# Graph network of four layers in float32: natural squares of the adjacency by pairs in 4 KB runs, six of them swapped in place, and a bank for the last features

**Profile.** One profiled execution on the slowest core, in us unless ns is written; L12 is line 12 of the kernel. 1 busy time (PEld: TensorE's weight loads), 2 busy tenths in 40 slices (PEclk: granted clock), 3 DMA queues, 4 the chain that ended last, 5 costly groups with the idle time before them and its releaser, 6 DMA issues.

```text
span 1041.8 us, 11917 instructions
## 1 busy us (share of the span) xinstructions
PE 927.4 (89%) x4290; PEld 457.8 (44%) x4290; DVE 485.1 (47%) x1313; ACT 261.8 (25%) x709; POOL 74.6 (7%) x88
## 2 busy tenths in 40 slices
PE   5999999998999999898788899999999999999600
PEld 4565665665665434333223353444444444334300
DVE  6786856666531535435256433342124211455545
ACT  3676655554544412211000130000000000000000
POOL 4000000000000000000000010111102200000173
PEclk9999999999999999999999999999999999999855
DMA  9999999999999999999999999999989998995012
GB/s 308 398 417 419 420 421 420 422 422 420 423 420 403 375 393 400 408 412 391 387 387 406 409 418 421 421 388 348 349 294 361 368 353 318 372 422 211 17 37 44
DMA packets 99599, 375.64 MB, mean 361 GB/s; under 512 B 19344, under 2 KB 19408, under 8 KB 71760
## 3 DMA queue, kind: packets, MB, share of 16 engines
q1 hardware_dynamic: 86352, 297.81, 73.7%
q10 hardware_dynamic: 9216, 67.11, 15.3%
q0 software_dynamic: 3968, 9.90, 2.9%
HBM read 305.59 MB, written 69.21 MB: 360 GB/s over the span
## 4 chain that ended last, share of the span: by engine, by line
PE 77%; DMA 13%; POOL 3%; DVE 3%; issue 3%; ACT 0%; SPq 0%; POOLq 0%; DVEq 0%; ACTq 0%
PE pe_far L776 28%; PE pe_near L779 18%; DMA arena<-in_adj_dram 13%; PE pe_turn L749 10%; PE pe_rows L857 4%; POOL vectors L722 3%; PE pe_more L749 3%; PE pe_far L779 2%; PE pe_far L821 2%; PE pe_more L821 2%; PE pe_turn L801 2%; PE pe_near L801 2%; PE pe_flip L850 1%; PE pe_rows L1026 1%; PE pe_turn L938 1%
## 5 line engine op out<-in xcount | busy, mean ns | idle before, releaser
L776 PE MATMUL pe_far<-arena,vectors 128*128 128x512 f32 x672 | 296.9, 595 | 0.6 <-DVE vectors L1580 0.5
L779 PE MATMUL pe_near<-arena,vectors 128*64 128x512 f32 x880 | 212.3, 608 | 7.6 <-ACT half_sums L1135 5.0
L776 PEld LDWEIGHTS pe_far<-arena,vectors 128*128 128x128 f32 x672 | 124.9, 191 | 143.3 <-issue 142.3
L1313 DVE MAX8 top<-arena 128x8 f32<-128x512 f32 x256 | 158.3, 681 | 61.7 <-DMA arena<-in_adj_dram 58.4
L1110 ACT ACTIVATE arena<-pe_turn 128x512 f32<-128x512 f32 x240 | 137.1, 595 | 138.2 <-PE pe_turn L749 137.0
L749 PE MATMUL pe_turn<-ident,arena 128*128 128x128 f32 x960 | 124.6, 281 | 16.9 <-issue 9.6
L749 PEld LDWEIGHTS pe_turn<-ident,arena 128*128 128x128 f32 x960 | 109.3, 144 | 59.0 <-issue 47.6
L779 PEld LDWEIGHTS pe_near<-arena,vectors 128*64 128x64 f32 x880 | 56.1, 137 | 111.2 <-issue 84.0
L712 POOL DMA_INDIRECT pulled_sums<-in_adj_dram,cut_no_u x32 | 30.5, 952 | 793.0 <-DVE vectors L1305 586.6
L1567 DVE TENSOR_TENSOR sums<-pe_far,sums 64x512 f32<-64x512 f32 x14 | 9.6, 683 | 150.4 <-PE pe_far L776 150.4
L833 PE MATMUL pe_turn<-arena,vectors 128*64 128x512 f32 x224 | 54.0, 603 | 14.0 <-DMA arena<-in_adj_dram 13.9
(11 more groups left out here) (180 smaller groups left out, 679.5 us busy)
## 6 DMA issues: line engine op xcount, KB each, us to landing
arena<-turned_scratch SPq DMA_DIRECT2D x153, 1024.0 KB, 10.2
arena<-in_adj_dram SPq DMA_DIRECT2D x128, 1024.0 KB, 18.3
turned_scratch<-arena ACTq DMA_DIRECT2D x64, 1024.0 KB, 8.4
vectors<-in_x_dram SPq DMA_DIRECT2D x8, 128.0 KB, 14.1
feats_scratch<-below SPq DMA_DIRECT2D x8, 128.0 KB, 3.0
out_dram<-shared SPq DMA_DIRECT2D x4, 256.0 KB, 2.6
pulled_sums<-in_adj_dram,cut_no_u POOLq DMA_INDIRECT x32, 7.9
vectors<-feats_scratch,neighbour_u POOLq DMA_INDIRECT x32, 2.4
```

What stands on the lines that cost most here:

```text
L776: ins = pe.matmul(bank[:, :], vectors[:, k * PB + b, slot:slot + 2, :].rearrange("p a f -> p (a f)"), tile, start=(first and b == 0), stop ...
L779: ins = pe.matmul(bank[side(b), :], vectors[:, k * PB + b, slot, :], tile, start=(first and b < 2), stop=(last and b >= 2))
L1313: ins = dve.max(top8[:, m, :], lying(square, m))
```

**Starting point.**

- median of 3 runs: 1041.7 us
- profiled execution, its own time: 1043.66 us
- its span: 1041.8 us
- PE busy: 927.4 us (89%)
- DVE busy: 485.1 us (47%)
- DMA share, slices 2 to 35 of 40: 0.8 to 0.9 and more
- chain that ended last: PE 77%, DMA 13%, POOL 3%, DVE 3%
- loads from the input, of the turned scratch: 128 and 153, 1 MB each
- stores to the scratch: 64, 1 MB each

**Reference program.**

```python
N, F = 4096, 64                       # adj: 4096 x 4096 float32, 64 MB; x: 4096 x 64
# layer 0, two hops:   x = tanh(concat([adj @ x, x]) @ W[k])
# layer 1:             deg = adj.sum(axis=0) + 1; z = rsqrt(deg)[:, None] * (x @ W)
#                      relu(rsqrt(deg)[:, None] * (adj.T @ z + z) + b)
# layer 2 (Chebyshev): t0 = x, t1 = adj @ x, t2 = 2 adj @ t1 - t0, t3 = 2 adj @ t2 - t1
#                      sum of t_k @ weight[k]
# layer 3 (attention): softmax(leaky_relu(a_self + a_neigh) - 1e10 * (1 - adj)) @ feats, 8 heads, relu
# each layer:          x = layernorm(x + layer(x))
```

**Change tried.**

- Natural squares in rows 0 to 7 of the upper triangle are read for the pulls in pairs of columns (2c, 2c + 1), two halves of 256 rows and 1 MB each, with runs of 4 KB; before, squares of 512 x 512 with runs of 2 KB. For odd rows the pair holds the square left of the diagonal too. Column panels of the lower triangle are read in the same pairs. Pulls then take 40 tiles (36 before), columns 24 (28 before).
- The twelve squares that the second hop transposes again are now whole pairs: columns 4 to 7 of rows 0 and 1, 6 and 7 of rows 2 and 3.
- For below, the squares of rows 2 to 4 in column panels 0 and 1 (six) are swapped in place; before, rows 1 to 7 of column panel 0 (seven). The scratch is read once more, 154 tiles.
- All column pulls come before the first below item; y2 is normalised in the order 6, 5, 4, 3, 2, 1, 0, 7.
- The last panel's features are written to a PSUM bank of their own.
- The seed of the inverse root takes one VectorE operation instead of two.
- In the first hop, the first four squares of row 0 are single loads (two before).

```diff
+AGAIN = {0: (2, 3), 1: (2, 3), 2: (3,), 3: (3,)}
 def is_early(i, k):
-    return i > 3 or (k - i) % 2 == 0
+    return k // 2 not in AGAIN.get(i, ())
...
-def column_pulls(k):
-    return [(COLUMN, k, r) for r in range(k + 1, PANELS)]
+def column_pulls(c):
+    return [(COLUMN, c, r) for r in range(PANELS - 1, 2 * c + 1, -1)]
...
-    seq += column_pulls(6) + column_pulls(5) + column_pulls(4) + pulls(ROW_ORDER[HOP2][-1])
-    seq += column_pulls(3) + column_pulls(2) + column_pulls(1) + belows(6) + belows(5) + belows(4)
-    seq += column_pulls(0) + belows(3) + belows(2) + belows(1) + belows(0)
+    seq += column_pulls(2) + column_pulls(1)[:-1] + pulls(ROW_ORDER[HOP2][-1]) + column_pulls(1)[-1:]
+    seq += column_pulls(0) + belows(6) + belows(5) + belows(4) + belows(3) + belows(2) + belows(1) + belows(0)
...
 def is_paired(stage, i, k):
-    return stage == HOP1 and (i > 0 or k > 1)
+    return stage == HOP1 and (i > 0 or k > 3) or stage == HOP2 and is_again(i, k)
+HELD_TO = 5
+def is_swapped(k, r):
+    return k < 2 and 1 < r < HELD_TO
+SWAPS = [(k, r) for k in (1, 0) for r in range(2, HELD_TO)]
+Y2_ORDER = (6, 5, 4, 3, 2, 1, 0, 7)
...
     if is_paired(*item):
-        return [(HOP1, i, c // 2, half) for half in range(2)]
+        return halves(HOP1 if stage == HOP1 else PULL, i, c // 2)
     if stage == PULL:
-        return [(HOP2 if is_again(i, k) else PULL, i, k) for k in pair(i, c)]
+        return halves(PULL, i, c)
+    if stage == COLUMN:
+        return halves(COLUMN, c, i)
     if stage == BELOW:
-        return [(BELOW, i, r) if i else (COLUMN, i, r) for r in pair(i + 1, c)]
+        return [load for r in pair(i + 1, c)
+                for load in (halves(COLUMN, r, i // 2) if is_swapped(i, r) else [(BELOW, i, r)])]
...
+        def feats_bank(i):
+            if i == ROW_ORDER[CHEB3][-1]:
+                return pe_turn[0][:, :].rearrange("p (b n) -> p b n", b=PB)
+            return pe_rows
...
-            def pull_column(k):
-                pe.wait_ge(evacuated, PB * len(TURN_LIST))
-                need(pe, column_taken, PANELS - 2 - k - 1)
-                for square in column_pulls(k):
-                    r = square[2]
-                    have(square)
+            def pull_column(items):
+                for item in items:
+                    _, c, r = item
...
+                    for load in loads_of(item):
+                        have(load)
                     for m in range(PB):
-                        ins = pe.matmul(bank_of(square)[side(m), :], z[:, r * PB + m, :], slot_of(SLOT[square])[:, m, :],
-                                        start=(r == k + 1 and m < 2), stop=(r == PANELS - 1 and m >= 2))
+                        for k in pair(0, c):
+                            ins = pe.matmul(bank_of(item)[side(k), :], z[:, r * PB + m, :], lying((COLUMN, r, k), m),
+                                            start=(r == PANELS - 1 and m == 0), stop=(r == 2 * c + 2 and m == PB - 1))
                     ins.then_inc(pulled, 1)
...
-            pull_column(6)
-            pull_column(5)
-            pull_column(4)
+            pull_column(column_pulls(2))
+            pull_column(column_pulls(1)[:-1])
             pull_row(ROW_ORDER[HOP2][-1])
-            pulled_rows(7)
-            pull_column(3)
+            pull_column(column_pulls(1)[-1:])
             pulled_rows(6)
-            pull_column(2)
+            pull_column(column_pulls(0)[:1])
             pulled_rows(5)
-            pull_column(1)
+            pull_column(column_pulls(0)[1:3])
             pulled_rows(4)
+            pull_column(column_pulls(0)[3:5])
+            pulled_rows(3)
+            pull_column(column_pulls(0)[5:])
             below_rows(6)
-            pulled_rows(3)
             below_rows(5)
             pulled_rows(2)
             below_rows(4)
-            pull_column(0)
+            swap(0)
             pulled_rows(1)
-            swap(1)
-            below_rows(3, (2, 3))
+            below_rows(3, (1, 2))
             pulled_rows(0)
-            below_rows(2, (4, 5, 6))
-            below_rows(1, (7,))
+            below_rows(2, (3, 4, 5))
+            pulled_rows(7)
+            below_rows(1)
             below_rows(0)
...
             def feats_of(i):
-                next_rows(("feats", i))
+                if i == ROW_ORDER[CHEB3][-1]:
+                    pe.wait_ge(rows_taken, ROWS_NO["f3", i] + 1)
+                else:
+                    next_rows(("feats", i))
...
             def inverse_root(y, v_in, t):
-                link(dve.tensor_scalar(t.bitcast(U32), v_in.bitcast(U32), 1, None, ALU.logical_shift_right))
-                link(dve.tensor_scalar(y.bitcast(I32), t.bitcast(I32), -1.0, float(0x5F3759DF), ALU.mult, ALU.add))
+                link(dve.tensor_scalar(y.bitcast(I32), v_in.bitcast(I32), -0.5, float(0x5F3759DF), ALU.mult, ALU.add))
```

More of the change, by code:

```diff
@@ L44 @@
 W_H1A, W_H1X, W_H2A, W_H2X, W_GCN, W_C0, W_C1, W_C2, W_C3, W_GAT = range(10)
-S_H1, S_H2, S_GCN, S_ONE, S_C3 = range(5)
+S_H1, S_H2, S_ONE, S_C3 = range(4)
 S_EVEN, S_ODD, S_C2 = range(3)
@@ L173, in last_scan @@
 def last_scan(load):
-    if len(load) == 4:
+    if len(load) == 4 and load[0] == HOP1:
         return max(SCAN_NO[HOP1, load[1], k] for k in (2 * load[2], 2 * load[2] + 1))
@@ L189, in loads_of, with halves @@
     if is_paired(*item):
-        return [(HOP1, i, c // 2, half) for half in range(2)]
+        return halves(HOP1 if stage == HOP1 else PULL, i, c // 2)
     if stage == PULL:
-        return [(HOP2 if is_again(i, k) else PULL, i, k) for k in pair(i, c)]
+        return halves(PULL, i, c)
+    if stage == COLUMN:
+        return halves(COLUMN, c, i)
     if stage == BELOW:
-        return [(BELOW, i, r) if i else (COLUMN, i, r) for r in pair(i + 1, c)]
+        return [load for r in pair(i + 1, c)
+                for load in (halves(COLUMN, r, i // 2) if is_swapped(i, r) else [(BELOW, i, r)])]
     return [item]
+def halves(stage, i, c):
+    return [(stage, i, c, half) for half in range(2)]
 def load_times():
@@ L326, in bank_order @@
     rows.append(("hop2", ROW_ORDER[HOP2][-1]))
-    rows += [("pulled", k) for k in range(PANELS - 1, -1, -1)]
+    rows += [("pulled", k) for k in Y2_ORDER]
     for i in ROW_ORDER[CHEB1]:
@@ L545, in lying @@
         def lying(square, m):
-            if not is_paired(*square):
+            stage, i, k = square
+            if (stage, i, k) in SLOT:
                 return slot_of(SLOT[square])[:, m, :]
-            _, i, k = square
-            start = SLOT[HOP1, i, k // 2, m // 2] * TILE + (2 * (m % 2) + k % 2) * PANEL
+            start = SLOT[PULL if stage == HOP2 else stage, i, k // 2, m // 2] * TILE + (2 * (m % 2) + k % 2) * PANEL
             return arena[:, start:start + PANEL]
@@ L644, in load @@
                 stage, i, k = square
-                if stage in (HOP1, PULL) or square in TURN_NO:
+                if stage == HOP1:
                     source = adj[i * PANEL:(i + 1) * PANEL, k * PANEL:(k + 1) * PANEL]
-                elif stage == COLUMN:
-                    source = adj[k * PANEL:(k + 1) * PANEL, i * PANEL:(i + 1) * PANEL]
                 else:
@@ L795, in multiply_below @@
                     for r in held:
-                        square = (BELOW, k, r) if k else (COLUMN, k, r)
-                        have(square)
-                        if k == 0 and b == 0:
-                            pe.wait_ge(swapped_back, PB * r)
+                        if is_swapped(k, r):
+                            tile = lying((COLUMN, r, k), b)
+                            pe.wait_ge(swapped_back, PB * SWAPS.index((k, r)) + b + 1)
+                        else:
+                            have((BELOW, k, r))
+                            tile = slot_of(SLOT[BELOW, k, r])[:, b, :]
                         lone = len(held) == 1
-                        ins = pe.matmul(bank[side(b if lone else r), :], vectors[:, k * PB + b, 0, :],
-                                        slot_of(SLOT[square])[:, b, :], start=(b <= lone), stop=(b >= PB - 1 - lone))
+                        ins = pe.matmul(bank[side(b if lone else r), :], vectors[:, k * PB + b, 0, :], tile,
+                                        start=(b <= lone), stop=(b >= PB - 1 - lone))
                 ins.then_inc(multiplied, 1)
@@ L815, in pull_row @@
                     need(pe, sent_taken, n - 1)
-                    held = loads_of(item)
+                    for load in loads_of(item):
+                        have(load)
                     for m in range(PB):
[L818 to L822, removed]
-                    ins.then_inc(pulled, 1)
-            def pull_column(k):
-                pe.wait_ge(evacuated, PB * len(TURN_LIST))
-                need(pe, column_taken, PANELS - 2 - k - 1)
-                for square in column_pulls(k):
-                    r = square[2]
-                    have(square)
+                        for k in pair(0, item[2]):
```

(85 more changed lines are left out.)

17 lines of the change are left out of this document (8 added, 9 removed).

**After the run.** The kernel now needs 0.63% less time.

Over 14 executions of each, the kernel after the change takes 1035.76 us (median; 1030.79 to 1040.49) and the kernel before 1042.12 us (1039.68 to 1046.39); the ratio is 0.9937, 95% interval 0.9925 to 0.9948. Timed once more, the same pair gave 1035.49 against 1043.12 us, ratio 0.9923 (0.9902 to 0.9943). So the change gains 6.4 to 7.6 us where 13.7 were forecast.

A forecast was written before the change was run, and what follows sets the result against it. Transfers bound the kernel from about 385 to 587 us, TensorE after that. Gains of 9 (rate), 2.1 (one swap less) and 2.4 us (end), with the reordering's 3 us used up by waits, gave 1028 us, range 1020 to 1036.

The forecast's parts named there:

- the rest of the sum: Beside the rate: 2.1 us for one swap less, 2.4 us at the end; the reordering's 3 us count as used up.
- The longer runs: 64 natural tiles behind the first stage, 4 KB runs: 2.50 us a tile at 419 GB/s, 0.20 less; 9 us counted.
- The stretch behind the column pull: Six below tiles move there: pull ends about 15 us earlier, TensorE then has some 10 us more, about 3 us net gain.
- One swap less: Swaps on TensorE: one swap of 16 transposes less takes 2.1 us off TensorE.
- The reordering itself: Below work behind the last column pull: 3 us net gain, taken as used up by waits for normalised rows.
- The load ring: Load buffers: no term in the sum; only the slower case mentions waiting for whole pairs.
- The end: Last features in a bank of their own: 2.0 us less; shorter root: 0.4 us; together 2.4 us.
- The way in which the forecast thought the time could come out slower: Run length does not hold the rate at 387; whole pairs and four late normalisations stall TensorE: 1045 us; slower 0.09.

**Why the prediction was right in its direction and wrong in its size.**

The forecast was 1028 us, from 1041.7; the measured gain is 6.4 us, a little under half of that. The main cause of the gain is the length of the runs: with the 64 natural tiles behind the first hop read in 2 KB runs again, and everything else left as changed, the kernel takes 1042.2 us, ratio 1.0011 to the kernel before (0.9991 to 1.003), where the changed kernel has 0.9937. The runs of 4 KB are worth 0.74%, 7.7 us, and without them nothing measurable is left.

The step that failed is the rest of the sum. Beside 9 us for the rate, the forecast added 4.5 us (2.1 for one swap less, 2.4 for the end) and took everything else as cancelling out. With 2 KB runs this rest measured a loss of 1.1 us, between 0.9 gained and 3.1 lost. So of the 7 us that are missing, 1.3 belong to the rate and 5.6 to the rest. The traces show most of these behind the column pull; how much the ring of load buffers adds in the median is only bounded.

**The longer runs (9 us forecast): right.** The rate at 510 to 545 us rose from 387 to 409 GB/s, and back to 386 with 2 KB runs. The forecast took 419, the rate of 8 KB runs; the pace became 2.56 us per MB instead of 2.50. The measured 7.7 us (9.2 by a second timing of the pair) fits the 9 us. The Trainium skill, "DMA: Bandwidth & Descriptors", section "Why small descriptors are slow (HBM only)", names a fixed cost of about 3 cycles per packet beside 32 bytes per cycle. Here a run is a packet by the counts (64 tiles in 2 KB runs instead of 4 KB: 16384 packets more), so an estimate from that page is 67 cycles for 2 KB and 131 for 4 KB, 2.3% less per byte; the trace shows 5.7% more rate, so the page has the direction but not the size.

**The stretch behind the column pull (the step that failed): 12.9 us more were forecast, 16.7 measured.** Six tiles of below work moved behind the column pull. The forecast let the pull end 15 us earlier and gave it all back in what follows: 10 us for the tiles, some 2 for an extra normalisation, 3 for waits; one swap less was to take 2.1 us off. At the same run length of 2 KB the pull did end 14.5 us earlier (573.0 instead of 587.5 us), but from there to the first Chebyshev stage it took 71.7 instead of 55.0 us. TensorE is busy for 65.5 us of it instead of 54.2, 11.3 more where the forecast had 9.9, and idle for 6.2 us instead of 0.8, 5.4 more where it had 3: for a scratch tile, for a normalisation, for banks that VectorE frees. So the Chebyshev stages begin 2.2 us later than before the change, and not 2.1 us earlier. The changed kernel with its 4 KB runs has the same 71.7 and 6.2 us.

**One swap less (2.1 us forecast): right in TensorE's busy time, not seen in the total.** Seven swaps became six, 2.2 us less by the transposes' busy time. But with the six tiles put back ahead of the column pull, the stretch behind it took 55.3 us, with seven swaps it had taken 55.0: TensorE was busy 1.6 us less and idle 1.9 us more. Putting two normalisations ahead of VectorE's additions removed one wait, and the stretch went from 71.7 to 71.2 us: a late tile took its place. The time, 1033.4 us with a ratio of 0.9904 to 0.9937, does not tell this kernel from the changed one. So this credit should have been set against the idle time of the stretch in which it falls.

**The reordering itself (nothing forecast): right.** Putting the six tiles back ahead of the column pull measured 1034.6 us, ratio 0.9931, no difference; the pull ends 17 us later and what follows takes 16 us less. What work fills in a stage bound by transfers is missing later, where TensorE sets the pace.

**The load ring (put at nothing by the forecast): a cost, in the executions with a stop.** The forecast counted bytes and rate, and asked nothing of the order in which slots come free. Since whole pairs are kept for the pull, all eight tiles of the two rows' retained pairs are held in a ring of ten until row 0 is pulled, and the loads behind them wait. In a trace of the same second hop without any stop of TensorE, the rate over 357 to 375 us is 355 GB/s; with the pull of row 0 earlier it is 388 to 413. There is also little lead: half a pair was issued only at 343.93 us, for transposes that could have begun at 356.4, 12.4 us later. When it lands in 9.2 us all is well; when it takes 17.3 us, as in the profiled execution of the changed kernel (16.9 us in a second one), TensorE stops for about 5 us, its granted clock is 0.81 over the stretch, the pull that frees the slots comes later, and the rate falls to 221 GB/s. The last pair of the column pull then begins at 569.17 or 568.76 us, against 560.80 with the dip alone and 559.07 to 561.76 with the earlier pull. So a stop costs some 8 us there, and some 7 us at the end (profiled spans of 1038.7 and 1038.6 us against 1031.3 and 1031.4 in two kernels with the same second hop and no stop); the dip alone costs 0 to 2 us.

On the median the ring weighs less. Pulling row 0 earlier gave ratios of 0.9894, 0.9912 and, with two normalisations moved too, 0.992; the changed kernel has 0.9937 and 0.9923; one slot less gave 0.9956 (1037.8 us). So the earlier pull is worth 0 to 4 us, about 2 on average. In how many executions of the changed kernel the stop comes is open: both profiled ones have it, and they are the slowest of their 14 and 7. Why the same load takes 9 us in one execution and 17 in another is open too. The Trainium skill, the same page, section "Why a DMA increments its semaphore by 16 and not by 1", says that a transfer runs on up to 16 engines that finish independently, so that the slowest share sets the landing; no run here shows which share was late.

**The end (2.4 us forecast): right.** With a bank of their own the last features start at 979.04 us while VectorE still normalises; the stored features leave at 982.04 us instead of 984.45, though the last Chebyshev matmuls of both traces end at the same time, and the rest of the end is 0.7 us shorter with the shorter root: 3.1 us in these two traces. It was not undone in a run of its own.

These parts do not add up to the medians. The stretch behind the column pull (4.3 us worse than forecast) and the end (0.7 us better) make 3.6 of the 5.6 us; the other 2 us are the size of the ring, but are not told apart from the spread between executions. Each trace is one execution: with 2 KB runs the profiled span was 2.8 us shorter than before the change, while the medians show no gain.

The way in which the forecast thought the time could come out slower was that run length is not what holds the rate, and that pairs and late normalisations stall TensorE. Its first half was wrong. Its second was right in part: a late pair did stop TensorE, and the wait for a normalisation is 1.12 us.

**What to carry to other kernels.**

When a transfer is made larger, or its tile must stay longer, list for each load what frees its slot and how many work items lie between that and its first use; a gain in rate is lost again where that lead (12.4 us here) is shorter than a late landing (17.3 us). Longer runs can be priced beforehand from the pace of tiles at either run length in the same trace, counted over the stretch that transfers bound. Work taken off an engine is a gain only if the engine is not then idle in the same stretch, so list the waits of that stretch before the credit is added. When one execution is profiled and its own time stands out among the timed ones, compare it with the traces of kernels that share the code, before a cause is built on it.

**What the runs showed of the hardware that was not expected.**

- The same load of 1 MB, issued within 1 us of the same place in the same code, landed after 9.2 us in one execution and 17.3 us in another, with the transfers at 421 GB/s in both while it was issued. It was not late alone: the load issued before it, the other half of the pair, landed after 10.0 and 13.4 us.
- A wait for such a landing can stand in the profile as "issue" (4.96 us) without a releaser; the landing time of the load named it.
- After TensorE's stop of 4.96 us its 16 transposes took 3.65 instead of 2.08 us: the granted clock was 0.50 at 360 to 365 us (1.2 GHz) and 1.00 (2.4 GHz) again from 370 us. A short wait can do it as well: in the kernel with 2 KB runs the clock was 0.50 at 378 to 380 us after a wait of 1.98 us, and 16 matmuls took 5.35 instead of 3.60 us. In the kernel with one slot less it stayed at 1.00 after waits of 1.99 and 1.84 us.

```profile
360.00:365.00 5.00, 3.68 (x18) 3.38 (x20) 0.00 (x0) 1.79 (x3) 0.00 (x0) 0.50 0.49 202
370.00:375.00 5.00, 5.00 (x26) 1.69 (x24) 0.10 (x1) 0.31 (x1) 0.00 (x0) 1.00 0.38 157
```
